# Transposes by transposing transfers in a fused attention and feed-forward layer

### What does this kernel compute?

```
xn = (x - mean(x)) / sqrt(var(x) + 1e-5)             # x: (16, 2048, 1024) f32

Q, K, V = xn @ Wq, xn @ Wk, xn @ Wv                  # 1024 -> 128, one head
logits = einsum('bqd,bkd->bqk', Q, K) * 128 ** -0.5
attn = softmax(where(causal, -inf, logits))
att = einsum('bqk,bkd->bqd', attn, V) @ Wo

hidden = xn @ W1 + b1                                # 1024 -> 4096
imag = wi * sin(theta + hidden * 0.1)
q = hidden + (cos(theta) * wr + sin(theta) * wi) * imag * 0.1
ffn = relu(q) @ W2 + b2                              # 4096 -> 1024

out = x + att + ffn
```

### What does the change do?

Token tiles of group 2 on are transposed by a transfer that SyncE issues, from `xn_tm` straight into `xn`. For the probabilities of tiles 4 to 31, VectorE multiplies the rows in place by the reciprocal sums, and a transfer from SyncE transposes `pr` into `pT`. Logits and use of the second tile, and the use of the first, are put into later slots, and more slots get a short `lag`. Groups 0 and 1 keep the old way.

```diff
+        def ln_move(tile, t_norm):
+            g, tt = divmod(tile, 2)
+            dst = xn[xn_buf[g]][:].rearrange("p (k n) -> p k n", k=NCD)[
+                :, :, tt * 128:(tt + 1) * 128]
+            sp.after(t_norm, f1_done[g - 3] if g >= 3 else None)
+            t_xn[g, tt] = t_tm_free["tm"] = l_xt.start(
+                sp, lambda e: e.dma_start_transpose(dst, xn_tm[:]))
...
             t = dve.mark(lambda e: e.reciprocal(sm[J % 2][:, 1:2], sm[J % 2][:, 0:1]))
+            if J >= 4:
+                dve.after(t)
+                state["exp"] = t_diag[J] = dve.mark(lambda e: e.tensor_scalar(
+                    pr[:, 0:n], pr[:, 0:n], sm[J % 2][:, 1:2], None, ALU.mult))
+                return
             dve.after(t, state["pt"])
...
+        def probs_move(J):
+            n = (J % 16 + 1) * 128
+            dst = pT[:, 0:n].rearrange("p (c q) -> p c q", q=128)
+            sp.after(t_diag[J], state["pv"])
+            state["pt"] = t_pt[J, n_seg(J) - 1] = l_pt.start(
+                sp, lambda e: e.dma_start_transpose(dst, pr[:, 0:n]))
...
             def trans(tile):
-                ln_transpose(tile, xn_tm[:], "tm", ln_state[tile])
+                ln_move(tile, ln_state[tile])
...
         def plan_att(g):
             base = 32 * (g - 1)
+            a, b = 2 * g, 2 * g + 1
             at(base + 3, lambda: qk(g))
             at(base + 4, lambda: vv(g))
-            plan_tile(2 * g, base + 5, base + 10, base + 14, base + 18)
-            plan_tile(2 * g + 1, base + 17, base + 22, base + 26, base + 30)
+            for si in range(n_seg(a)):
+                at(base + 5 + si, lambda si=si: logits(a, si))
+                at(base + 18 + (0, 0, 1, 2)[si], lambda si=si: logits(b, si))
+            at(base + 10, lambda: expo(a))
+            at(base + 22, lambda: expo(b))
+            at(base + 11, lambda: probs_move(a))
+            at(base + 26, lambda: weighted(a))
+            at(base + 26, lambda: probs_move(b))
+            at(base + 33, lambda: weighted(b))
+            for s, e, left in ((12, 14, 3), (14, 18, 4), (24, 26, 3), (26, 33, 4)):
+                for slot in range(base + s, base + e):
+                    lag[slot] = left
```

More of the change, by code:

```diff
@@ L165, in build_nc @@
         l_wqkv = land("l_wqkv")
+        l_xt = land("l_xt")
+        l_pt = land("l_pt")
         l_wo = land("l_wo")
@@ L303, in ln_transpose @@
             t_tm_free[tm_key] = t
-            dve.after(t, f1_done[g - 3] if g >= 3 else None)
+            dve.after(t)
             dst = xn[xn_buf[g]][:].rearrange("p (k n) -> p k n", k=NCD)[
@@ L350, in vv @@
                 V_tm[:, pos:pos + GT], psA[b][:, 0:GT]))
-        state = {"exp": None, "pt": None}
+        state = {"exp": None, "pt": None, "pv": None}
         t_max, t_exp, t_diag, t_pt, t_o = {}, {}, {}, {}, {}
@@ L426, in weighted @@
                     pe.do(fn)
-            t = pe.mark(fn)
+            state["pv"] = t = pe.mark(fn)
             act.after(t, wo_done[g - 2] if g >= 2 else None)
```

### What did one profiled run look like?

How to read it: one execution, slowest core, us unless ns; L and a number is a source line. 1 busy time by engine, 2 the same in 40 slices (tenths; PEclk the granted TensorE clock), 3 DMA queues, 4 the chain that set the end, 5 groups by cost and what they waited for, 6 DMA issues and landing times.

```text
span 1074.4 us, 21334 instructions; the slowest of 8 cores (1067.4 to 1074.4 us)
## 1 busy us (share of the span) xinstructions
PE 1016.5 (95%) x7498; PEld 703.6 (65%) x7632; DVE 600.1 (56%) x1529; ACT 421.7 (39%) x803; POOL 69.5 (6%) x122
## 2 busy tenths in 40 slices
PE   3789899999999999999999999999999999999998
PEld 2556567666666766667667666666767666676665
DVE  5554565555556555565555556555555555554544
ACT  1244442434444344443334433344442534435421
POOL 4100100100001000010000001000000100000000
PEclk9998999999999999999999999999999999999999
DMA  9999733122132311322114132311323123140131
GB/s 190 169 178 179 134 85 132 26 66 89 21 118 41 109 31 21 118 41 96 43 28 130 21 119 40 118 22 20 121 38 119 23 57 99 21 118 2 49 70 40
DMA packets 26313, 84.35 MB, mean 79 GB/s; under 512 B 3296, under 2 KB 3424, under 8 KB 24672
## 3 DMA queue, kind: packets, MB, share of 16 engines
q0 software_dynamic: 7776, 34.61, 19.3%
q1 hardware_dynamic: 18000, 48.28, 12.9%
q10 hardware_dynamic: 432, 0.10, 0.0%
HBM read 84.02 MB, written 16.78 MB: 94 GB/s over the span
## 4 chain that ended last, share of the span: by engine, by line
PE 85%; ACT 5%; DMA 3%; issue 3%; DVE 2%; another core or an unknown queue 0%; POOL 0%; ACTq 0%; DVEq 0%; POOLq 0%
PE psW L450 39%; PE psO L522 36%; PE psA L319 3%; DMA W_sb<-w 3%; PE psA L297 2%; PE psA L404 1%; PE psA L339 1%; PE psO L502 1%; ACT pr L389 1%; PE psA L421 1%; ACT L392 1%; ACT L387 1%; ACT ss L460 1%; PE psA L365 1%; ACT pT L412 1%
## 5 line engine op out<-in xcount | busy, mean ns | idle before, releaser
L450 PE MATMUL psW<-xn,W_sb 128*128 128x256 bf16 x4096 | 533.5, 275 | 17.4 <-DMA W_sb<-w 9.8
L450 PEld LDWEIGHTS psW<-xn,W_sb 128*128 128x128 bf16 x4096 | 398.9, 98 | 158.1 <-issue 28.2
L522 PE MATMUL psO<-W_sb,rb 128*128 128x512 bf16 x1939 | 492.2, 380 | 9.6 <-DVE X L481 2.0
L460 ACT ACTIVATE ss<-psW,ph_sb 128x256 bf16<-128x256 f32 x512 | 239.3, 473 | 601.9 <-PE psW L450 433.3
L466 DVE SCALAR_TENSOR_TENSOR u<-ss,Rp_sb,psW 128x256 f32<-128x256 bf16 x512 | 245.3, 479 | 326.2 <-ACT ss L460 325.0
L522 PEld LDWEIGHTS psO<-W_sb,rb 128*128 128x128 bf16 x2048 | 198.1, 98 | 162.2 <-issue 4.1
L473 DVE TENSOR_SCALAR rb<-u,fp_sb 128x256 bf16<-128x256 f32 x512 | 178.1, 348 | 40.1 <-DVE u L466 11.8
L277 POOL TENSOR_SCALAR rs<-mv 128x1 f32<-128x1 f32 x32 | 7.4, 230 | 822.2 <-DVE mv L275 815.8
L481 DVE TENSOR_TENSOR X<-psO,X 128x512 f32<-128x512 f32 x80 | 49.7, 681 | 1.7 <-PE psO L522 1.7
L376 DVE TENSOR_SCALAR_CACHE_REDUCE lg<-psA 128x512 f32<-128x512 f32 (+2 forms) x80 | 48.2, 603 | 0.0
L297 PE MATMUL psA<-idn_sb,xn_tm 128*128 128x128 bf16 x232 | 18.5, 225 | 26.3 <-DVE pr L287 15.0
(11 more groups left out here) (50 smaller groups left out, 319.8 us busy)
## 6 DMA issues: line engine op xcount, KB each, us to landing
X<-x SPq DMA_DIRECT2D x60, 512.0 KB, 6.3
X<-b2rep POOLq DMA_DIRECT2D x32, 512.0 KB, 5.6
out<-X SPq DMA_DIRECT2D x64, 256.0 KB, 2.2
W_sb<-w POOLq DMA_DIRECT2D x12, 1024.0 KB, 64.2
W_sb<-w POOLq DMA_DIRECT2D x8, 512.0 KB, 16.4
Wqkv_sb<-wqkv POOLq DMA_DIRECT2D x1, 768.0 KB, 21.5
Wo_sb<-wo POOLq DMA_DIRECT2D x1, 256.0 KB, 35.6
fp_sb<-fpar ACTq DMA_DIRECT2D x1, 64.0 KB, 6.4
```

The lines of the kernel that those rows point to most:

```text
L450: fn = lambda e, k=k: e.matmul(psW[u % 2][:, 0:GT], w1_block(c, k), xg[:, k * GT:(k + 1) * GT], start=(k == 0), stop=(k == NCD - 1), skip_ ...
L460: t_sin[u] = act.mark(lambda e: e.activation(ss[u % 2][:], psW[u % 2][:, 0:GT], AF.Sin, scale=0.1, bias=ph_sb[:, c:c + 1]))
L522: fn = lambda e, i=i, tt=tt, h=h, u=u, c=c: e.matmul(psO[i][:], rb[u % NRB][:, tt * 128:(tt + 1) * 128], W2_sb[:, c * D + h * 512:c * D + ...
```

### How fast was the old version?

| | |
|---|---|
| time, median of 3 (us) | 1075.53 (1074.95 to 1266.45) |
| profiled execution: time / span of the slowest core (us) | 1075.98 / 1074.4 |
| TensorE matmul, busy (us, share of the span) | 1016.5 (95%) |
| TensorE weight load | 703.6 (65%) |
| VectorE | 600.1 (56%) |
| ScalarE | 421.7 (39%) |
| GpSimd | 69.5 (6%) |
| share of TensorE matmul in the chain that ended last | 85% |
| mean granted TensorE clock of the slowest core | 0.993 |

### Faster or slower?

The kernel needs nearly the same time, 0.43% less.

| | before | after |
|---|---|---|
| time, median (us) | 1075.53 | 1069.98 (1069.43 to 1070.22) |
| ratio to before, 95% interval | | 0.9957 (0.9945 to 0.9968) |
| profiled execution: time / span (us) | 1075.98 / 1074.4 | 1070.22 / 1068.7 |
| TensorE matmul, busy (us, share) | 1016.5 (95%) | 992.3 (93%) |
| VectorE, busy | 600.1 (56%) | 591.3 (55%) |

The account below looks back on a forecast made before the run. The prediction took TensorE, busy 95% of the span, to bound the kernel. From 1075.5 us it took 12.6 (token transposes), 14.7 (probability matmuls) and 11 (bank waits), added 8 (new idle): 1045 us, range 1030 to 1078.

Parts of the forecast that it names:

- the stated 1030 to 1078 us: Whole kernel: the range given around the predicted 1045 us, with chance 0.62 of being faster by over 2%.
- the sum: Whole kernel: 1075.5 - 12.6 - 14.7 - 11 + 8 = 1045 us, TensorE work and waits removed, new idle added.
- a plain 512 KB load's 6.3 us: Transfers, which had no row: a plain load's landing time; twice that was said to nearly fit the slots.
- the tightest place in the steady schedule: Between the second tile's move and its use: seven slots of about 1.8 us, some 12 us.
- strongest way to the other side: Transposing at four times 6.3 us: TensorE and VectorE wait about 6 us per group, 14 groups; about 1200 us.
- the 11.2 us before the PSUM banks: TensorE's token transposes idle 8.1 us for casts of pT and 3.1 us for o_fm; most should go.
- 26 x 0.45 + 11.2: TensorE: eight transposes of a token tile hold it 0.45 us; 11.2 us is their idle before PSUM banks.
- 14.7 us for their matmuls: TensorE: 262 of 272 probability matmuls, those of tiles 4 to 31, go at 56 ns each.
- The 8 us put on TensorE for VectorE's scaling: TensorE idle of 0.3 us on each of 28 tiles, as scaling behind each exponential delays the release of psW.
- up to 26.5: VectorE scaling 262 x 128 columns of probabilities, at the normalisation's 809 ns per 1024 columns: at most 26.5 us.
- not 1.6 us: VectorE: a scaling piece of up to 1.6 us behind each exponential, delaying the release of psW.

### Why was the prediction wrong?

**The main cause.** The kernel gained 5.5 us and not 30 because the first transposing transfer, issued at 53.1 us while the weights were still loading, needed 60.1 us to land. It kept the only token buffer, so VectorE stood 39.1 us before the next normalisation and TensorE 37.1 us behind VectorE. With the two token tiles of that one group transposed on TensorE again and nothing else changed, the kernel took 1040.17 us, 3.3% less than before, against 1069.98 us as it came. That 1069.98 us lies inside the stated 1030 to 1078 us is luck: no term of the sum stands for a single late landing.

**The step that failed.** The prediction priced the transfers by a plain 512 KB load's 6.3 us, which is the median over the whole run, looked for the tightest place in the steady schedule, "between the second tile's move and its use", and so gave their landing no term in the sum. It did not look at the stage in which the first of them runs. There it could have been read, in the kernel before: DMA busy 9 tenths or more in the first four of the page's 40 slices, and the X loads issued from 45 to 60 us and from 60 to 115 us landing in 12.9 and 12.3 us, where the median is 6.3:

```profile
DMA  9999733122132311322114132311323123140131
...
X<-x SPq DMA_DIRECT2D x1, 512.0 KB, 12.9
...
X<-x SPq DMA_DIRECT2D x1, 512.0 KB, 12.3
```

That alone would have said a late landing, though not one of 60 us. The prediction's strongest way to the other side did name the right wait, VectorE's for the token buffer, but as a cost in every group; it came once.

**Why 60 us.** In the middle of the wait the queue with the weights and the queue with the transposing transfer moved packet for packet, 456 and 456 in 20 us. Over 16 engines that is 28.5 turns, 0.70 us each, nearly all of it the weights' packet (97.5% of the time). A token tile of 256 KB in pieces of 256 bytes is 1,024 packets, 64 turns on each engine, which makes an estimate of 45 us; with the X load issued 0.4 us ahead on the same queue, which took 13.3 us, it makes 58 us against 60.1 measured. A plain copy of as many bytes, likewise in 256-byte pieces and in the same place, took 59.0 us, and in 2 KB pieces 19.7 us: the number of packets sets it beside this stream, and not the transposing. The Trainium skill, "DMA: Bandwidth & Descriptors", section "Queues, rings and completion order", says that each DMA engine goes round its queues packet by packet; the equal packet counts agree with that.

**What was right.** TensorE's part: 28 token tiles and 262 probability matmuls left its queue, and the 11.2 us before the PSUM banks went too. Moving the tokens of groups 3 to 15 alone took 25.5 us off the kernel before, against 26 x 0.45 + 11.2 = 22.9 us by the sum. With the probabilities moved as well another 10.6 us went, against 14.7 us for their matmuls. The steady state had room for the transfers: with group 2 back on TensorE the medians were 4.0 us for tokens and 3.4 us for probabilities, between a 256 KB store's 2.6 and a 512 KB load's 6.5. The Trainium skill, "Advanced Engine Details and Errata", section "X-Bar Transpose (TRN2)", calls transposing transfers as fast as plain ones; the 60.1 us of the transposing transfer and the 59.0 us of the plain copy in the same pieces agree with that. The medians do not settle it, as no run has a plain copy in 256-byte pieces without the weights beside it.

**What was mis-sized.** The 8 us put on TensorE for VectorE's scaling did not come: the scaling took 14.9 us in all and not up to 26.5, and 754 ns for the longest rows, of 2048 columns, and not 1.6 us. It goes from bf16 to bf16 where the row it was priced from read f32; that this is the reason wasn't tested. TensorE's wait for VectorE's `u` was 3.9 us without the late landing, as before the change. In its place the denser slots for the second tile's logits brought 5.3 us of waits in eight tiles, TensorE waiting for VectorE to empty a bank. Without the late landing the sum of 1045 us would have been off by 5, in part because a wait that did not come stood for one that was not foreseen.

### What carries over to other kernels?

When work is moved to transfers, price the first of them in the stage in which it runs, by the landing times of that stage, and count its packets and not only its bytes: beside the weights here every packet of 256 bytes took a turn with one of about 8 KB. Then ask what the buffer it reads holds up; here a late landing that nobody yet needed stopped an engine, because the next tile had the same source buffer. In the run without the wait TensorE first read those tokens at 104.5 us, 30 us after VectorE had stopped for their buffer; whether a second buffer alone would have kept the gain was not run. A change whose gain is spread over a whole run can be eaten by one event in it, so look for the longest single wait before doubting the steady state.

### What did the runs show of the hardware?

Beside the stream of weights the size of the pieces decided on every core: the plain copy of 256 KB landed in 54.6 to 60.0 us on the eight cores in pieces of 256 bytes, against 14.1 to 20.4 us in pieces of 2 KB. The load behind it on the same queue paid too: the next X load took 45.1 us in the one run and 12.9 in the other. A long wait also had a short tail in the clock: in the kernel after the granted clock was 0.50 (the 1.2 GHz level) from 80 to 110 us, when TensorE had nothing to do, and the first eight matmuls behind the wait took 1.87 us where the same eight took 1.04 us at the full clock.
